# Local attention in a long transformer kernel: normalising a pair of heads one slot later, turning and weighing one slot later, third buffer of probabilities

**Profiler page.** One profiled execution on the slowest core, in us unless ns is written; L12 is line 12 of the kernel. 1 busy time (PEld: TensorE's weight loads), 2 busy tenths in 40 slices (PEclk: granted clock), 3 DMA queues, 4 the chain that ended last, 5 costly groups with the idle time before them and its releaser, 6 DMA issues. The chain is left out here.

```text
span 2714.7 us, 41908 instructions
## 1 busy us (share of the span) xinstructions
PE 2029.2 (75%) x14328; PEld 1260.0 (46%) x14329; DVE 1503.1 (55%) x3591; ACT 1222.1 (45%) x2855; POOL 1092.5 (40%) x1086
## 2 busy tenths in 40 slices
PE   3882578757765698769549966589999999649837
PEld 1442355524553233347337744346666666425425
DVE  5666765466645678444465453445555555467533
ACT  1562366426652367523214422256666666414412
POOL 2320676047720343143100024256766767425222
PEclk7896799878987699879769877789999999869959
DMA  5630000020000523011110012210000000023102
GB/s 143 83 37 6 1 1 1 1 95 1 1 1 8 115 44 50 2 48 55 52 53 1 1 49 61 62 68 1 1 1 1 1 1 1 1 32 48 20 24 61
DMA packets 80028, 83.71 MB, mean 31 GB/s; under 512 B 13984, under 2 KB 75168, under 8 KB 78784
## 3 DMA queue, kind: packets, MB, share of 16 engines
q1 hardware_dynamic: 67568, 59.82, 11.1%
q0 software_dynamic: 10528, 20.44, 2.3%
q10 hardware_dynamic: 1728, 0.79, 0.2%
HBM read 42.39 MB, written 19.05 MB: 23 GB/s over the span
## 5 line engine op out<-in xcount | busy, mean ns | idle before, releaser
L2280 POOL TENSOR_SCALAR L3x_prob<-L3x_prob,L3x_inverse 128x512 f32<-128x512 f32 x256 | 395.8, 1565 | 182.9 <-DVE L3x_inverse L2458 182.9
L2420 DVE CUSTOM_DVE_ANT_0 L3x_prob<-L3x_pS,L3x_mask_now 128x512 f32<-128x512 f32 x256 | 166.0, 686 | 147.4 <-PE L3x_pS L2288 147.4
L2365 ACT ACTIVATE L3x_prob<-L3x_prob,L3x_row_top 128x512 f32<-128x512 f32 x256 | 183.0, 715 | 73.0 <-DVE L3x_row_top L2420 73.0
L922 DVE TENSOR_REDUCE L1x_row_top<-L1x_pS 128x2 f32<-128x1024 f32 x128 | 155.2, 1223 | 57.7 <-PE L1x_pS L737 57.0
L866 ACT ACTIVATE L1x_prob_by_key<-L1x_pX 128x512 f32<-128x512 f32 x256 | 146.1, 597 | 85.9 <-PE L1x_pX L744 82.0
L2301 PE MATMUL L3x_pT<-const,L3x_prob 128*128 128x128 f32 x1024 | 136.7, 277 | 10.9 <-POOL L3x_prob L2280 10.9
L1804 ACT ACTIVATE L0f_prob<-L0f_prob,L0f_row_top 128x128 f32<-128x128 f32 (+1 forms) x256 | 106.5, 422 | 50.8 <-DVE L0f_row_top L1863 50.6
L2288 PE MATMUL L3x_pS<-L3x_kT,L3x_qT 64*128 64x512 f32 x512 | 128.5, 620 | 0.0
L2301 PEld LDWEIGHTS L3x_pT<-const,L3x_prob 128*128 128x128 f32 x1024 | 115.1, 141 | 25.2 <-POOL L3x_prob L2280 14.8
L2357 PE MATMUL L3x_pO<-L3x_probT,L3x_v 128*64 128x256 f32 x1024 | 125.7, 388 | 0.7 <-ACT L3x_o_turned L2406 0.7
L2427 DVE COPY L3x_probT<-L3x_pT 128x512 f32<-128x512 f32 x128 | 88.5, 692 | 39.1 <-PE L3x_pT L2301 38.9
(11 more groups left out here) (504 smaller groups left out, 5310.6 us busy)
## 6 DMA issues: line engine op xcount, KB each, us to landing
L0x_key_stack<-xw SPq DMA_DIRECT2D x48, 128.0 KB
L1x_key_stack<-xw SPq DMA_DIRECT2D x96, 64.0 KB
L3f_stacks<-L3f_qk_part SPq DMA_DIRECT2D x96, 64.0 KB
fw<-in_f_L3f SPq DMA_DIRECT2D x1, 4483.5 KB, 13.5
fw<-in_f_L1f POOLq DMA_DIRECT2D x1, 4359.0 KB
fw<-in_f_L0f POOLq DMA_DIRECT2D x1, 3890.0 KB
fw<-in_f_L2f SPq DMA_DIRECT2D x1, 3460.0 KB, 11.9
L0x_query_stack<-xw SPq DMA_DIRECT2D x42, 64.0 KB
```

Of the source, the lines that this page charges most:

```text
L922: dve.tensor_reduce(m.top[:, g % 3, at:at + 2], m.pS[:, j % 2, :].rearrange("p (t k) -> p t k", k=SK), AX_X, ALU.max, negate=True).then_in ...
L2280: pool.tensor_scalar(prob(u, h, t), prob(u, h, t), m.inverse[:, u % 2, h, t:t + 1], None, ALU.mult).then_inc(a.normed, 1)
L2365: act.activation(prob(u, h, t), prob(u, h, t), ACT.Exp, scale=-1.0, bias=m.top[:, u % 2, h, t:t + 1], accum_out=m.total[:, u % 2, h, t:t + ...
L2420: dve.tensor_tensor_reduce(prob(u, h, t), m.pS[:, 2 * t + h, :], m.mask_now[:, b % 2, :], -1.0, 3.0e38, ALU.add, ALU.min, accum_out=m.top[ ...
```

**Timings so far.**

- time, median of three runs: 2725.44 us (2718.52 to 2729.93)
- profiled execution: 2716.45 us, its span 2714.7 us
- busy share of the span: PE 75%, DVE 55%, ACT 45%, POOL 40%
- exponentials of the changed phases (L1804): 256, first at 316.6 us, last at 781.9 us
- masks (L1863), reciprocals (L1879), normalising (L1677, L1679), turning (L1753), weighing (L1708): in the same two phases

**Computes.**

```python
def local_attention(q, k, v):
    b, h, n, d = q.shape
    w = n // WINDOW
    bq = q.reshape(b, h, w, WINDOW, d) * QK_SCALE
    ...
    bk, bv = (look_around(bk), look_around(bv))   # previous window beside this one
    ...
    sim = jnp.einsum('bhwid,bhwjd->bhwij', bq, bk)
    mask = (i < j) | (i > j + WINDOW) | (j == -1)
    sim = jnp.where(mask, -jnp.finfo(sim.dtype).max, sim)
    attn = jax.nn.softmax(sim, axis=-1)
    out = jnp.einsum('bhwij,bhwjd->bhwid', attn, bv)
    return out.reshape(b, h, n, d)

def _layer(x, wqkv, qs, ksc, wo, lg, lb, w1, b1, w2, b2):
    h = shift_token(x)
    q, k, v = jnp.split(h @ wqkv, 3, axis=-1)
    ...
    q = l2norm(q) * qs
    k = l2norm(k) * ksc
    q, k = rotary_xpos(q, k)
    o = local_attention(q, k, v)
    x = x + o.transpose(0, 2, 1, 3).reshape(b, n, INNER) @ wo
    ...
```

**Patch.** Reciprocals and normalising of pair u move from slot u to slot u+1, its turning from u+1 to u+2, its copies and its weighing from u+2 to u+3, the copy of its output from u+3 to u+4. On VectorE the reciprocals now stand at the head of a slot, ahead of the copy and the mask addition; before they stood behind the mask addition and the first product of the rotation. Probabilities, row tops, sums and reciprocals get a third buffer, and the mask addition of pair j waits for the turning of pair j-3. The output projections of a sequence's two tiles move from offsets 7 and 8 to 8 and 11. No computation is added or left out.

```diff
-        self.slots = range(-13, self.count + 5)
+        self.slots = range(-13, self.count + 8)
...
-        self.prob = sb("prob", [P, 2, 2, 3 * P])
+        self.prob = sb("prob", [P, 3, 2, 3 * P])
...
-        self.top = sb("row_top", [P, 2, 2, QT])
-        self.total = sb("row_total", [P, 2, 2, QT])
-        self.inverse = sb("inverse", [P, 2, 2, QT])
+        self.top = sb("row_top", [P, 3, 2, QT])
+        self.total = sb("row_total", [P, 3, 2, QT])
+        self.inverse = sb("inverse", [P, 3, 2, QT])
...
-    INVERT, DIVIDE, TURN, VALUE, OUT = (-8,), (-7, -6), (-6, -3), (-3, -2), (7, 8)
+    INVERT, DIVIDE, TURN, VALUE, OUT = (-8,), (-7, -6), (-6, -3), (-3, -2), (8, 11)
...
 (gpsimd)
-                if a.is_pair(j):
-                    pool.wait_ge(a.reversed, j + 1)
-                    pool.tensor_tensor(prob(j)[:, :, first], prob(j)[:, :, first],
-                                       each(m.inverse[:, j % 2, :, 0], P), ALU.mult)
-                    pool.tensor_tensor(prob(j)[:, :, second], prob(j)[:, :, second],
-                                       each(m.inverse[:, j % 2, :, 1], P + WIDE), ALU.mult).then_inc(a.normed, 1)
+                u = j - 1
+                if a.is_pair(u):
+                    pool.wait_ge(a.reversed, u + 1)
+                    pool.tensor_tensor(prob(u)[:, :, first], prob(u)[:, :, first],
+                                       each(m.inverse[:, u % 3, :, 0], P), ALU.mult)
+                    pool.tensor_tensor(prob(u)[:, :, second], prob(u)[:, :, second],
+                                       each(m.inverse[:, u % 3, :, 1], P + WIDE), ALU.mult).then_inc(a.normed, 1)
...
 (tensor: turning, then weighing)
-                u = j - 1
+                u = j - 2
                 if a.is_pair(u):
                     pe.wait_ge(a.normed, u + 1)
...
-                u = j - 2
+                u = j - 3
                 if a.is_pair(u):
                     b, c = a.where(u)
                     pe.wait_ge(a.first_copied, u + 1)
...
 (scalar: copy of the turned probabilities, then of the output)
-                u = j - 2
+                u = j - 3
...
-                u = j - 3
+                u = j - 4
...
 (vector)
-                u = j - 2
+                u = j - 1
+                if a.is_pair(u):
+                    dve.wait_ge(a.exped, 4 * (u + 1))
+                    dve.reciprocal(m.inverse[:, u % 3, :, :], m.total[:, u % 3, :, :]).then_inc(a.reversed, 1)
+                u = j - 3
                 if a.is_pair(u):
                     dve.wait_ge(a.turned, u + 1)
...
-                    if j >= 2:
-                        dve.wait_ge(a.turned, j - 1)
+                    if j >= 3:
+                        dve.wait_ge(a.turned, j - 2)
...
-                if a.is_pair(j):
-                    dve.wait_ge(a.exped, 4 * (j + 1))
-                    dve.reciprocal(m.inverse[:, j % 2, :, :], m.total[:, j % 2, :, :]).then_inc(a.reversed, 1)
```

More of the change, by code:

```diff
@@ L1650, in local_phase @@
         first, second = slice(0, P), slice(P + WIDE, 3 * P)
-        prob = lambda u: m.prob[:, u % 2, :, :]
+        prob = lambda u: m.prob[:, u % 3, :, :]
         probT = lambda u, i: m.probT[:, u % 2, i, :]
@@ L1804, in _ @@
                             act.activation(prob(j)[:, i, part], prob(j)[:, i, part], ACT.Exp, scale=-1.0,
-                                           bias=m.top[:, j % 2, i, t:t + 1],
-                                           accum_out=m.total[:, j % 2, i, t:t + 1]).then_inc(a.exped, 1)
+                                           bias=m.top[:, j % 3, i, t:t + 1],
+                                           accum_out=m.total[:, j % 3, i, t:t + 1]).then_inc(a.exped, 1)
                 at = a.tile_at(j, MAKE)
@@ L1864, in _ @@
                                                      ALU.add, ALU.min,
-                                                     accum_out=m.top[:, j % 2, i, t:t + 1]).then_inc(a.topped, 1)
+                                                     accum_out=m.top[:, j % 3, i, t:t + 1]).then_inc(a.topped, 1)
                 turn = a.tile_at(j, ROTATE)
```

**Estimate beforehand.** No engine was full; engines waiting for each other in program order set the pace. About 2.7 us for each of 16 tiles, 43 us, counted at six tenths as 25 us, less one or two for the drain: 2700 us, range 2670 to 2722.

**Effect.** New time over old: 0.9924, so faster.

| | before | changed |
|---|---|---|
| median of the runs | 2723.1 us (2718.52 to 2729.93) | 2705.07 us (2693.54 to 2708.26) |
| span of the profiled execution | 2714.7 us | 2691.8 us |

The ratio is 0.9924, with a 95% interval of 0.9895 to 0.9953: 18 us faster in the medians, 22.9 us in the two profiled executions. The profiled execution of the changed kernel is the fastest of its four (2693.5 us, the others 2702.7 to 2708.3 us), so what is read from its trace is on the large side of the gain in the medians. The page after has these lines where the earlier trace rows showed those of before; the slices are now 67.3 us.

What follows compares the result with a forecast made beforehand.

Steps and rivals of the forecast that it cites:

- VectorE's wait: VectorE, before the reciprocals: it stands 11.9 us over 100 us until the exponentials are done; no gain of its own counted.
- The division: GpSimd's division of queries and keys starts at once; about 2.7 of 3.08 us saved on 16 tiles, 43 us, counted 25.
- the prediction's mechanism: On GpSimd, normalising a slot later lets the division start sooner, so TensorE waits less for divided tiles; counted 25 us.
- Turning's input: On TensorE, the turning of probabilities, one slot later, finds its input ready; no size given.
- The drain: End of a phase: it grows longer, three slots with nearly nothing in them, costing one or two us.
- The strongest way to the other side: VectorE's reciprocals, late in 16 of 64 slots, delay copy and mask addition 1.2 us each, division wins nothing: 2744 us.

**Why the time fell, and what the prediction had right and wrong.**

The forecast was 2700 us, 25 us less than before; measured were 2705 us, 18 us less. Size and direction held, but most of the gain came by another road than the one that was priced. Waits and busy times below are those of the first phase, from its first to its last scores, where nothing else is said.

**The main cause.** VectorE stood in program order for the exponentials of a pair, and behind that wait stood the copy of turned probabilities that TensorE needs. With that wait alone taken out of the kernel before (GpSimd then waited for the exponentials itself), the whole kernel took 2709 us, 13.7 us less than the kernel before in the same series of runs (ratio 0.9942 to 0.9974); the whole change took 18 us off. GpSimd stood behind the same exponentials, and letting it go on gave the rest, whose size is less sure. By traces, for the first phase of local attention (first projection to last output; 233.7 us before, 220.4 us changed):

| what was changed | phase | difference to before |
|---|---|---|
| turning a slot later, third buffer | 231.2 us | -2.5 us |
| VectorE's wait for the exponentials taken away | 228.4 us | -5.3 us |
| that wait taken away, turning later, third buffer | 228.0 us | -5.7 us |
| reciprocals and normalising later, turning as before, third buffer | 237.6 us | +3.9 us |
| the whole change | 220.4 us | -13.3 us |

In the second and third rows VectorE took reciprocals of a constant, so that the probabilities were not divided by their sums; the phase's work is the same in size. In the second row TensorE was busy for 131.2 us (130.2 before) and idle for 32.7 us (38.8 before). In these traces VectorE's freedom from that wait is worth 5.3 us and normalising a slot later on GpSimd 7.6 us more, the latter only with turning later as well. The traced execution of the whole change is the fastest of its four, though, while those of the second and third rows lie at their medians. By the medians the whole change is some 5 us below the two kernels without VectorE's wait (2705 against 2709 and 2710 us), and the intervals of the ratios overlap (0.9895 to 0.9953 against 0.9942 to 0.9974). So the share of normalising later is not settled in size. The second phase gives -2.2, -5.0, -5.0, +4.7 and -12.7 us for the same rows. The two phases gained 26.0 us in the traces, 2.3 us of which the stretch between them gave back at a granted clock of 0.84 in place of 0.86.

**VectorE's wait: named but not priced.** The prediction counted the 11.9 us over 100 us in which VectorE stood for the exponentials as a step toward GpSimd's division. It had a price of its own. Behind the reciprocals in VectorE's program stood the copy that empties the bank for TensorE's next turning: in one slot VectorE waited 1.54 us, and TensorE 1.40 us for that copy. The probabilities for it had been turned by 394.83 us, and the copy started at 399.00 us, after the reciprocals and the other instructions before it. VectorE's wait fell from 31.2 to 5.2 us per phase, TensorE's for the copies from 6.2 to 0.6. That is 5.6 us; TensorE's waits for normalising and for divided tiles (queries and keys that GpSimd has divided by their norms) fell by 2.9 us each, and its idle time fell by 10.9 us in all. The Trainium skill, "TensorE: Matmul & The Clock Gate", section "Architectural detail: the array is 16× 32×32, not 1× 128×128", calls the queues of ScalarE and VectorE strict first-in first-out; these rows agree.

**The division: the step that failed.** The prediction summed 2.7 us of a 3.08 us wait for each of 16 divided tiles, 43 us, and counted six tenths of it as 25 us (it is 25.9; with the drain's one or two us the sum comes to about 2701 us). That sum was more than there was to win: before the change TensorE stood 12 times and 38.0 us for divided tiles in the two phases together, and the 7.8 us over 100 us that the prediction read were those of every other sequence, with 3.1 us more in another line of the same list. No row had the 2.7 us either; GpSimd stood 1.27 us before the normalising of the slot shown. TensorE's waits for divided tiles fell from 19.0 to 16.1 us per phase, about 6 us in both. The tile that answers to the one with 3.08 us still waits 2.99 us. The reason given was that GpSimd "can go on to the division at once". It could not: its wait for the reciprocals fell from 53.5 to 18.9 us per phase, but that for the raw queries and keys, which ScalarE copies out behind the same exponentials, rose from 3.1 to 18.2 us. Of 56.6 us of lateness 37.1 us were left, 18.2 of them by the next door. GpSimd's work also met VectorE's products: one normalising went from 0.97 to 1.59 us, the division from 1.90 to 2.34 us.

**What normalising later did bring.** Against the kernel with VectorE's wait gone and turning late, it took the waits for divided tiles from 20.7 to 16.1 us and TensorE's busy time for the same instructions from 129.0 to 126.1 us, at a granted clock of 0.96 in place of 0.94. So in these two traces the prediction's mechanism exists, at 4.6 us per phase; the prediction counted 25 us for both phases. That the clock rose because TensorE idled less is argued; no run held the clock.

**Turning's input.** That turning would find its input ready was said and left out of the sum. It was a condition more than a gain: with reciprocals and normalising late and turning in its old slot TensorE stood 23.7 us per phase for normalising (3.4 us before), and the kernel took 2737 us. That wait alone does not make this kernel slower than the one before, since TensorE's other waits shrank: it idled 32.7 us in place of 38.8, but was busy for 140.2 us in place of 130.2 at a granted clock of 0.89 in place of 0.95, and why the clock was lower stays open. Turning later alone, with the third buffer, took 2720 us, not clear of the time before (ratio 0.9962 to 1.0005).

**The third buffer** was in the diff and not in the sum. With two, the mask addition stood 58.3 us per phase for the turning, and the kernel took 2767 us.

**The drain** was put at one or two us; it grew by 1.9 us in the first phase and 1.8 us in the second, 3.7 us in all, and holds 2.8 and 2.7 us of TensorE's work that the stretch of the pairs held before.

**The strongest way to the other side** had the reciprocals at the head of the slot wait for late exponentials in 16 of the 64 slots, 1.2 us each, and so hold up the copy and the mask addition. They waited 12 times and 10.5 us in the two phases, against 52 times and 62.4 us at their old place, so that wait shrank where the prediction feared a new one.

What stays open: with the reciprocals alone put back into their old place the kernel took 2735 us, 12 us slower than before. How much of that is the wait and how much the collision between GpSimd and VectorE is not shown, as no run took the collision away alone. Against the kernel in which normalising was put back as well (2720 us), the stretch of the pairs is 10.0 us longer, and 6.4 us of that is TensorE's busy time, at a granted clock of 0.90 in place of 0.95.

**What to carry to other kernels.**

When an engine waits in the middle of its program, look at what stands behind that wait and who needs it: here 1.54 us of VectorE before a 0.18 us reciprocal stood ahead of a copy that TensorE wanted. Moving a step of a pipeline later paid here only with its readers moved too and the buffers grown with them: the reciprocals, the turning or the third buffer put back alone each made the kernel 12 to 44 us slower than it was before the change. Before a wait is counted as won, add up all of it that the trace holds, and list what else its engine would wait for next, since two waits can have the same late source.

**What the runs showed of the hardware.**

Some instructions of VectorE and GpSimd became longer when the two engines worked beside each other. With the reciprocals alone put back, a rotation product of two SBUF inputs (128x512) took 1658 ns on average in place of 659, and a 128x32 maximum 1584 ns in place of 691. The mask addition, with one input from PSUM, stayed at 317 ns. A sum over one SBUF input (128x1024) did too, at 1.20 us (1203 ns on average, 1204 before): in the same kernel one starts at 388.34 us, beside an addition of GpSimd from 387.66 us to 390.00 us. It is not always VectorE that is longer: before the change the product at 349.60 us took 0.66 us, and GpSimd's normalising, which began beside it at 349.76 us, took 0.97 us in place of the 0.61 us of other slots. In the timeline of the kernel with the reciprocals put back, such a maximum starts beside GpSimd's squares and ends within 0.1 us of them (404.53 and 404.49 us):

```profile
402.38 2.11 POOL L1668 TENSOR_TENSOR L0f_squares<-L0f_raw 128x1024 f32<-128x1024 f32 x1 [2.98 <-ACT L0f_raw L1819]
...
402.66 1.87 DVE L1902 TENSOR_SCALAR L0f_norm<-L0f_inv_norm 128x32 f32<-128x32 f32 x1
```

The Trainium skill, "GPSIMD Engine Reference", section "1. Specifications", says that GpSimd's SBUF interfaces are shared with VectorE, with contention for VectorE instructions that have two SBUF inputs or run in a two-port mode. The product's rows agree for two inputs; no run here shows in which mode the maximum ran.
